# Scaling y two slots later, and a new first batch: rows by eight heads, stacks in two halves

### Which function is being tuned?

```python
B, T, D, H = 16, 512, 256, 16
xn = layernorm(x)
q, k, v = heads(xn @ wq + bq), heads(xn @ wk + bk), heads(xn @ wv + bv)
q, k = rope(q), rope(k)
y = softmax(q @ k.T * 16 ** -0.5) @ v
x = x + merge(y) @ wo + bo
f = layernorm(x)
out = x + int8(f / f_scale) @ int8(rhs / rhs_scale) * f_scale * rhs_scale   # scales: absolute maxima / 127
```

### What does the change do?

`SCALE_Y` goes from slot 26 to 28 of its batch (26 for the last but one), and in a slot `normalise_y` comes after unit E. For batch 0: tables, first biases and weights are laid out by two groups of eight heads (64 rows each), and loaded so; q and k stacks are filled by twice as many DMAs of half the size, the first eight heads first, with a semaphore for each half; the tables, biases and weights are laid out again for the other batches. Part of the first layer norm goes from POOL to VectorE, wq and wk are permuted separately, and TensorE multiplies identity matrices 84 times first. In the ending, the copy of `xqT` comes after the first half of the last layer norm.

```diff
-SCALE_Y = 26
+SCALE_Y = 28
-NEXT_TO_LAST = {LOAD_RES: 12, ...
+NEXT_TO_LAST = {SCALE_Y: 26, LOAD_RES: 12, ...
-ROPE_LOADS, BIAS_LOADS = 16 * 6, 16 * 5
+ROPE_LOADS, BIAS_LOADS = 16 * 12, 16 * 5
+WARM_UPS = 84
@@ SyncE
+            def put_first_parts(which, part, a):
+                stack = (q_stack, k_stack)[which]
+                for g, pair in enumerate(GROUPS):
+                    if pair[which] != part:
+                        continue
+                    for half in range(2):
+                        sp.dma_start(stack[2 * g + half:ROWS:ROWS // HALF, 0, 8 * a:8 * a + 8, :],
+                                     parts[64 * a:64 * a + 64, which, part, half, :]).then_inc(first_stacks[a], 16)
...
             sp.wait_ge(first_rounded, 1)
-            put_parts(0, 0, 0)
+            put_first_parts(0, 0, 0)
             sp.wait_ge(first_rounded, 2)
-            put_parts(0, 0, 1)
+            put_first_parts(0, 1, 0)
             sp.wait_ge(first_rounded, 3)
-            put_parts(0, 1, 0)
+            put_first_parts(1, 0, 0)
             sp.wait_ge(first_rest_q, 2)
-            put_parts(0, 0, 2)
+            put_first_parts(0, 2, 0)
+            put_first_parts(0, 0, 1)
+            put_first_parts(0, 1, 1)
+            put_first_parts(1, 0, 1)
+            put_first_parts(0, 2, 1)
+            sp.wait_ge(first_rope_products, 2)
+            sp.dma_start(cos_sb[:, :], cos).then_inc(tables_again, 16)
+            sp.dma_start(sin_sb[:, :], sin).then_inc(tables_again, 16)
@@ GpSimd
-            scale_and_shift(0, ln1_stats, mv1, ln1, ln1_rstd)
+            pool.wait_ge(first_var, 1)
+            nc.gpsimd.tensor_tensor(ln1[:, 1, :], ln1[:, 0, :], neg_half[:, :], ALU.pow).then_inc(first_rstd, 1)
...
-                    wait(pool, stack_loaded, PER_STACKS * b)
+                    if b == 1:
+                        for a in range(2):
+                            pool.wait_ge(first_stacks[a], PER_STACKS)
+                        pool.wait_ge(tables_again, 16 * 2)
+                    wait(pool, stack_loaded, PER_STACKS * (b - 1))
@@ ScalarE
-            act.dma_start(cos_sb[:, :], cos).then_inc(rope_loaded, 16)
-            act.dma_start(sin_sb[:, :], sin).then_inc(rope_loaded, 16)
+            for table, source in ((cos_sb, cos), (sin_sb, sin)):
+                for a, rows in enumerate(source.rearrange("(d a h) t -> a d h t", a=2, h=8)):
+                    act.dma_start(table[64 * a:64 * a + 64, :], rows).then_inc(rope_loaded, 16)
...
+            act.dma_start(bo_all[:, :], bo.partition_broadcast(P)).then_inc(bias_loaded, 16)
             with nc.allow_non_contiguous_dma(reason="biases of 256 numbers, once"):
                 for n, bias in enumerate((bq, bk)):
                     for half in range(2):
                         act.dma_start(bqk[:, half, n:n + 1],
+                                      bias.rearrange("(h s d) -> s d h", s=2, d=HALF)[half]).then_inc(biases_again, 16)
...
-            put_first_k(1)
+            put_first_k(1, 0)
             act.wait_ge(first_rest_k, 2)
-            put_first_k(2)
+            put_first_k(2, 0)
+            put_first_k(1, 1)
+            put_first_k(2, 1)
+            act.wait_ge(biases_again, 16 * 4)
...
-            act.wait_ge(next_xq_turned, 1)
-            for k in range(KT):
-                last = nc.scalar.copy(xqT[:, k, :], shared[:, :].bitcast(BF16)[:, k * T:(k + 1) * T])
-            last.then_inc(next_xqT, 1)
             act.wait_ge(stored, 16 * (LAST - 1))
             for half in range(2):
                 act.wait_ge(last_ln, half + 1)
...
+                if half == 0:
+                    act.wait_ge(next_xq_turned, 1)
+                    for k in range(KT):
+                        last = nc.scalar.copy(xqT[:, k, :], shared[:, :].bitcast(BF16)[:, k * T:(k + 1) * T])
+                    last.then_inc(next_xqT, 1)
@@ VectorE
+            nc.vector.tensor_scalar(ln1[:, 0, :], mv1[:, :, 1], EPS, 1.0, ALU.add, ALU.mult).then_inc(first_var, 1)
...
+            permute(0, wq_sb)
+            dve.wait_ge(first_rstd, 1)
+            nc.vector.scalar_tensor_tensor(out=ln1[:, 3, :], in0=mv1[:, :, 0], scalar=-1.0, in1=ln1[:, 1, :],
+                                           op0=ALU.mult, op1=ALU.mult).then_inc(first_shift, 1)
...
+            permute(1, wk_sb)
             dve.wait_ge(first_xT, 2)
...
             nc.vector.tensor_tensor(parts[:, 1, 2], k_whole, parts[:, 1, 1], ALU.subtract).then_inc(first_rest_k, 1)
+            permute_again()
...
                 unit(s, C)
-                normalise_y(s)
                 ln1_sums_of(s, 1)
                 unit(s, E)
+                normalise_y(s)
@@ TensorE
+            for _ in range(WARM_UPS):
+                last = nc.tensor.matmul(shared[:, 0:P], ident16[:, :], ident16[:, :], start=True, stop=True)
...
+                pe.wait_ge(wperm_made, which + 1)
...
             pe.wait_ge(stack_ones, 16)
+            pe.wait_ge(wperm_again, 1)
...
-                if h == 0 and pair == 0:
-                    wait(pe, stack_loaded, PER_STACKS * (b + 1))
+                if b == 0 and h % 8 == 0 and pair == 0:
+                    pe.wait_ge(first_stacks[h // 8], PER_STACKS)
+                elif h == 0 and pair == 0:
+                    wait(pe, stack_loaded, PER_STACKS * b)
```

More of the change, by code:

```diff
@@ L65 @@
 LAST = B - 1
-NEXT_TO_LAST = {LOAD_RES: 12, ADD_BO: 15, LN2_REUSE: 27, LN2_FIRST: 28, LN2_SECOND: 29, LN2_APPLY: 30}
+NEXT_TO_LAST = {SCALE_Y: 26, LOAD_RES: 12, ADD_BO: 15, LN2_REUSE: 27, LN2_FIRST: 28, LN2_SECOND: 29, LN2_APPLY: 30}
 NEXT_TO_LAST_WO = [(28, A), (28, E), (29, A), (29, E)]
@@ L143, in build @@
         bqk = sb("bqk", [P, 2, 2])
+        first_bqk = sb("first_bqk", [P, 2, 2])
         bv_all = sb("bv_all", [P, D])
@@ L226, in build @@
         ones16 = probs[:, 2, 1, 0:P].bitcast(BF16)
-        weights_loaded = sem("weights_loaded")
+        weights_loaded = [sem(f"weights_loaded{n}") for n in range(2)]
         rhs_loaded = sem("rhs_loaded")
@@ L232, in build @@
         first_x = [sem(f"first_x{n}") for n in range(TT)]
+        first_var = sem("first_var")
+        first_rstd = sem("first_rstd")
+        first_shift = sem("first_shift")
         first_ln = sem("first_ln")
@@ L260, in build @@
         stack_loaded = sem("stack_loaded")
+        first_stacks = [sem(f"first_stacks{a}") for a in range(2)]
+        tables_again = sem("tables_again")
+        biases_again = sem("biases_again")
+        wperm_again = sem("wperm_again")
         scores_full = sem("scores_full")
@@ L448, in _, with scale_and_shift, normalise @@
             pool.wait_ge(consts_made, CONSTS)
-            def scale_and_shift(b, stats, mv, ln, steps):
+            def scale_and_shift(b, stats, mv, ln, steps, skipped):
                 wait(pool, stats, b + 1)
                 nc.gpsimd.tensor_scalar(ln[:, 0, :], mv[:, :, 1], EPS, 1.0, ALU.add, ALU.mult).then_inc(steps, 1)
-                wait(pool, steps, 4 * b + 1)
+                wait(pool, steps, 4 * (b - skipped) + 1)
                 nc.gpsimd.tensor_tensor(ln[:, 1, :], ln[:, 0, :], neg_half[:, :], ALU.pow).then_inc(steps, 1)
-                wait(pool, steps, 4 * b + 2)
+                wait(pool, steps, 4 * (b - skipped) + 2)
                 nc.gpsimd.tensor_tensor(ln[:, 2, :], mv[:, :, 0], ln[:, 1, :], ALU.mult).then_inc(steps, 1)
-                wait(pool, steps, 4 * b + 3)
+                wait(pool, steps, 4 * (b - skipped) + 3)
                 nc.gpsimd.tensor_scalar(ln[:, 3, :], ln[:, 2, :], -1.0, 1.0, ALU.mult, ALU.mult).then_inc(steps, 1)
-            def normalise(b, stats, mv, ln, steps, source, target, done):
-                scale_and_shift(b, stats, mv, ln, steps)
-                wait(pool, steps, 4 * b + 4)
+            def normalise(b, stats, mv, ln, steps, source, target, done, skipped):
+                scale_and_shift(b, stats, mv, ln, steps, skipped)
+                wait(pool, steps, 4 * (b - skipped) + 4)
                 for n in range(TT):
@@ L475, in _ @@
             nc.gpsimd.tensor_tensor(parts[:, 0, 2], q_whole, parts[:, 0, 1], ALU.subtract).then_inc(first_rest_q, 1)
-            pool.wait_ge(rope_loaded, ROPE_LOADS)
             pool.wait_ge(bias_loaded, BIAS_LOADS)
@@ L489, in slot @@
                 if s == 16 * LAST - 5:
-                    pool.wait_ge(stack_loaded, PER_STACKS * B)
+                    pool.wait_ge(stack_loaded, PER_STACKS * (B - 1))
                     nc.gpsimd.memset(wo_lanes, 0.0).then_inc(lanes_zeroed, 1)
@@ L493, in slot @@
                 if b is not None:
-                    normalise(b, ln2_stats, mv2, ln2, ln2_rstd, residual(b), ffn_rows(b), ln2_done)
+                    normalise(b, ln2_stats, mv2, ln2, ln2_rstd, residual(b), ffn_rows(b), ln2_done, 0)
                 b = batch_after_first(s, LN1_APPLY)
                 if b is not None:
-                    normalise(b, ln1_stats, mv1, ln1, ln1_rstd, xn, xn, ln1_done)
+                    normalise(b, ln1_stats, mv1, ln1, ln1_rstd, xn, xn, ln1_done, 1)
```

(50 more changed lines are left out.)

### Where does the old version spend its time?

The page is one execution under the profiler, slowest core; times in us unless marked ns, Lnnn a source line. Parts: engine busy times, 40 slices in busy tenths (PEclk is TensorE's granted clock), DMA queues, the critical chain, the costliest instruction groups (busy, mean ns, idle before and its releaser), DMA issues.

```text
span 1101.2 us, 16409 instructions
## 1 busy us (share of the span) xinstructions
PE 1037.9 (94%) x5610; PEld 445.5 (40%) x5610; DVE 856.3 (78%) x1202; ACT 752.7 (68%) x1442; POOL 593.9 (54%) x651
## 2 busy tenths in 40 slices
PE   5479999999999999999999999999999999999995
PEld 2234333444444444444444344444444444442333
DVE  5596768788878877877887888787788878778856
ACT  1156777777677777767777776777777677777661
POOL 2371444738376573828557482855748285554141
PEclk9689999999999999999999999999999999999997
DMA  4312042332324233232423323242432323143011
GB/s 129 121 59 77 12 136 59 108 89 82 103 61 129 76 112 97 72 100 67 125 73 117 98 69 97 75 122 70 120 94 75 93 80 115 50 129 95 21 49 39
DMA packets 95077, 96.24 MB, mean 87 GB/s; under 512 B 15250, under 2 KB 90898, under 8 KB 94994
## 3 DMA queue, kind: packets, MB, share of 16 engines
q1 hardware_dynamic: 91682, 92.31, 28.9%
q10 hardware_dynamic: 3312, 2.89, 0.9%
HBM read 27.00 MB, written 8.88 MB: 33 GB/s over the span
## 4 chain that ended last, share of the span: by engine, by line
PE 86%; DVE 9%; POOL 2%; ACT 1%; issue 1%; DMA 0%; SPq 0%; DVEq 0%; POOLq 0%; ACTq 0%
PE y_acc L1180 21%; PE scoresT L1147 20%; PE scores L1162 19%; PE shared L1131 11%; PE shared L1122 10%; DVE rowmax L858 3%; PE shared L1092 2%; DVE yT L916 2%; PE shared L1088 1%; DVE f L841 1%; PE shared L1115 1%; PE scores L1235 1%; PE scores L1068 0%; DMA xn<-in_L_attn_x_dram 0%; ACT parts L580 0%
## 5 line engine op out<-in xcount | busy, mean ns | idle before, releaser
L858 DVE TENSOR_REDUCE rowmax<-scores 128x2 f32<-128x1024 f32 x512 | 615.9, 1218 | 151.4 <-PE scores L1162 149.2
L635 ACT ACTIVATE probs<-scoresT 128x512 f32<-128x512 f32 x1024 | 595.9, 603 | 145.8 <-PE scoresT L1147 130.0
L1147 PE MATMUL scoresT<-q_stack,k_stack 98*128 98x512 bf16 x1024 | 388.9, 383 | 6.4 <-ACT probs L635 5.2
L1162 PE MATMUL scores<-k_stack,q_stack 96*128 96x512 bf16 x1024 | 307.6, 382 | 7.9 <-DVE rowmax L858 7.9
L1180 PE MATMUL y_acc<-probs,v_ones 128*17 128x512 f32 x2016 | 265.3, 598 | 0.0
L1147 PEld LDWEIGHTS scoresT<-q_stack,k_stack 98*128 98x128 bf16 x1024 | 98.4, 97 | 207.6 <-ACT probs L635 142.1
L1162 PEld LDWEIGHTS scores<-k_stack,q_stack 96*128 96x128 bf16 x1024 | 98.3, 99 | 114.8 <-DVE rowmax L858 19.9
L518 POOL TENSOR_TENSOR f<-x,f 128x1024 f32<-128x1024 f32 x14 | 33.5, 2392 | 164.5 <-DVE f L841 164.5
L619 ACT ACTIVATE qk<-shared,bqk 128x256 f32<-128x256 f32 x120 | 57.1, 476 | 85.8 <-PE shared L1122 85.8
L504 POOL TENSOR_SCALAR f<-f,f_inv 128x256 f32<-128x256 f32 x56 | 25.7, 476 | 119.8 <-DVE f_inv L926 119.8
L649 ACT CAST parts<-qk 128x512 bf16<-128x512 f32 x120 | 74.3, 620 | 7.5 <-POOL qk L535 6.1
(11 more groups left out here) (156 smaller groups left out, 938.8 us busy)
## 6 DMA issues: line engine op xcount, KB each, us to landing
q_stack<-parts SPq DMA_DIRECT2D x192, 128.0 KB
k_stack<-parts SPq DMA_DIRECT2D x186, 128.0 KB
xn<-in_L_attn_x_dram SPq DMA_DIRECT2D x16, 512.0 KB, 4.0
y_raw<-y_quad SPq DMA_DIRECT2D x120, 64.0 KB
yT<-recips SPq DMA_DIRECT2D x30, 256.0 KB
x<-in_L_attn_x_dram SPq DMA_DIRECT2D x15, 512.0 KB, 4.2
out_dram<-f SPq DMA_DIRECT2D x14, 512.0 KB, 5.2
q_stack<-maxparts SPq DMA_DIRECT2D x128, 4.0 KB, 2.5
```

What stands on the lines that cost most here:

```text
L635: nc.scalar.activation(probs[:, h % 8, kt, :], scoresT[kt % 2][:, :], ACT.Exp, scale=SCALE).then_inc(exp_done, 1)
L858: nc.vector.tensor_reduce(rowmax[:, g % 2, col:col + 2], scores[pair][:, :, :], AX.X, ALU.max).then_inc(rowmax_done, 1)
L1147: nc.tensor.matmul(scoresT[kt % 2][:, :], k_stack[:, b % 2, h, kt * P:(kt + 1) * P], q_stack[:, b % 2, h, :], start=True, stop=True).then_ ...
L1162: last = nc.tensor.matmul(scores[pair][:, u, :], q_stack[0:ROWS, b % 2, h, qt * P:(qt + 1) * P], k_stack[0:ROWS, b % 2, h, :], start=True, ...
```

### What were the times without the change?

| what | before |
|---|---|
| time, median of 3 | 1104.13 us |
| profiled execution, span | 1102.96 us, 1101.2 us |
| PE, DVE, ACT, POOL busy | 1037.9, 856.3, 752.7, 593.9 us |
| PE busy in 200 to 1000 us | 790.17 of 800 us |
| PE busy in 0 to 40 us | 14.92 of 40 us |
| granted PE clock, 30 to 40 and 40 to 50 us | 0.59 and 0.50 of full speed |
| first layer norm's four POOL steps (L453, L455, L457, L459) | 1.25, 1.03, 0.20, 0.20 us |
| two copies of xqT near the end (L699) | 1.07 us |

### Faster or slower?

New time over old: 0.9942, so faster.

The changed kernel takes 1097.02 us (median of 5 runs, 1094.96 to 1098.44) against 1103.44 us before (5 runs, 1102.28 to 1104.85): 0.9942 of the time, with a 95% interval of 0.9926 to 0.9958, or 6.4 us less. The profiled executions took 1098.44 us after and 1102.96 us before, their spans are 1096.6 and 1101.2 us; the one of after is the slowest of its five.

What follows compares the result with a forecast made beforehand. TensorE was taken to bound the middle, idle about 1% of the time. From 1104.1 us, minus 8.7 (ffn moves' wait) and 1.8 (start), came 1093.6; predicted 1093.5 us, 8 times in 10 between 1089 and 1100 us.

Steps and rivals of the forecast that it cites:

- The wait for the ffn moves: Middle: TensorE's next q matmuls wait twelve times for VectorE to empty the shared ffn bank; all 8.7 us would go.
- With no new wait of that size: Middle: scaling yT later would cause no new wait near 8.7 us, since wo comes five slots later.
- The start: Batch 0 up to batch 1's first statistics: 1.76 us from warmed TensorE, 1.6 off POOL, less 1.6 for copies; leaves 1.8 us.
- Three of the first layer norm's four steps taken off POOL: Start, batch 0's norm: taking three POOL steps off the path gives an estimated 1.6 us.
- The second permutation on VectorE: Start: eight copies permuting the weights again stand on VectorE ahead of batch 1's statistics, costing about 1.6 us.
- The half stacks: Start: bring little, as batch 1's norm and transposes come before the first row scores in TensorE's order.
- The ending's copy: Ending: the moved copy counted as nothing, at most about 1 us.
- The way to end slower: ScalarE's queue held 14 us, SyncE's table reload late, yT's wait only shifted: about 1107 us; slower given 0.05.

### Why was the prediction right, and where it was not?

The time, 1097.0 us, lies inside the forecast of 1093.5 us (1089 to 1100), and on the forecast side. The main cause of the measured 6.4 us is the one forecast: VectorE used to scale yT ahead of the two moves that empty the shared bank of an ffn result, and TensorE waited for the moves. But one step failed, and the term of the start came out otherwise. That the time still fell into the range is in part luck: 10.5 us were forecast to be gained, the failed step gave 6.0 us back, and the middle gave 2.0 us more than forecast.

- **The wait for the ffn moves, forecast to give 8.7 us: right.** It is gone, and the middle gains a little more than the waits, 0.79 us a batch and 10.7 us up to the end of batch 14. With the yT move alone the kernel before gained 9.4 us by there. With all of the change but the yT move, no batch of the middle gained, and the waits for the ffn moves were 10.2 us. With yT left at its old slot but put behind the moves, the gain was 9.7 us up to batch 14's tenth head: the order in the slot is enough. Two slots later but still ahead of the moves was not run.
- **"With no new wait of that size": this step failed.** I looked at who reads yT, the wo matmul five slots later, and not at who waits for it. SyncE's gather of batch 14 writes `y_raw`, which batch 13's scaling reads, so two slots later yT means a later gather; SyncE issues in order, and at the last handover, from batch 14 to batch 15, eleven DMA issues, five of them the gather itself, stand between that wait and the row maxima that TensorE needs for batch 15. TensorE waited 4.0 us and then ran at half clock, 6.03 us in all. With batch 13's yT one slot earlier, and nothing else changed, 0.55 us of it were left and the kernel took 1091.85 us (0.9882 of before, where the change has 0.9942).
- **The start, forecast to give 1.8 us: a term that varies from one execution to the next.** The sum took a warmed TensorE for granted. In the change's profiled execution the granted clock was at its full level for TensorE's transposes, TensorE was idle for 1.72 us ahead of them and 1.61 us behind, and the q multiplies then took 6.43 us, at the half level up to 18.7 us (5.36 us before, and 6.08 us in another execution with the old start); batch 1's statistics began 0.98 us later than before. In three profiled executions of kernels with the same start the clock held, the multiplies took 3.70 us, and the statistics began at 31.1 to 31.3 us, 1.7 to 1.9 us ahead of the 32.99 us of before: there the forecast sum is met, though in part by things that it left out and that cancel: the transposes took 1.41 us and not 1.94, against the table load two points below. By the first exponential those are 2.1 to 3.7 us ahead. Without the warm-ups the kernel took 1099.27 us.
- **Three of the first layer norm's four steps taken off POOL, forecast to give 1.6 us inside that sum: nearly right.** From the start of VectorE's means and variances to the start of the normalised x it took 3.53 us before and 2.06 to 2.07 us in all six executions with the new start, 1.5 us less.
- **ScalarE's table load was left out of the sum.** ScalarE's first DMA issues grew from ten to 16, and the load of its table for the exponentials, which comes behind them, started at 11.0 to 11.2 us in all six, not at 7.26 us. ScalarE's half of the copy of xnT could only start at 12.41 to 12.63 us. In the five with warm-ups that was 0.6 to 1.1 us behind VectorE's half (0.2 us ahead of it before), and TensorE sat idle for 1.35 to 1.84 us ahead of the q multiplies (0.55 us before). What a table load ahead of these issues would give was not run.
- **The second permutation on VectorE, forecast to cost 1.6 us: nearly right**, 1.40 us, ahead of batch 1's statistics in every execution. **The half stacks, forecast to bring little: the trace agrees**, since in TensorE's order the first row scores come right behind batch 1's q matmuls, with no DMA wait between. The half stacks were not run alone.
- **The ending's copy, counted as nothing, at most 1 us:** behind the last exponential the end is 0.67 to 0.69 us shorter in all six executions with the moved copy, and no shorter in the one without it.
- **The way to end slower** that I gave, that ScalarE's issues cost the same for half the bytes and hold its queue for 14 us, did not come. Its twelve half-size issues took 9.12 us, 0.76 us each where the whole ones took 1.15, and were over at 40.5 us, ahead of the copy at 41.45 us.

The parts don't add up: the yT move alone gained 3.8 us, all the rest alone lost 2.2 us by the medians (1.0015 of before, 0.9999 to 1.003), and both together gained 6.4. The rest alone had VectorE waiting four times, 6.7 us in all, for the spread of the reciprocals, for which slot 26 left too little time and slot 28 left enough. So the two slots are worth something, if not for the ffn moves; their price is the last handover. Why the spread's DMAs land later with the new start is open.

### What carries over to other kernels?

When an instruction is moved later, list all that waits for it, also those that wait to overwrite its inputs, and follow each such wait down the queue that holds it: what stands behind it in order is late too, even when it has nothing to do with it. Where a wait of one engine goes away, look first at the order of the instructions in the slot; a move by whole slots can bring costs of its own. Don't count on work that warms TensorE where idle time stands between it and the work that it is for: the same warm-up gave 3.70 us in three executions, 5.40 and 6.43 us in two others. And an engine that issues DMAs does its own work behind them in program order: list what more issues put back, as here the table load.

### What did the runs show of the hardware?

The same 84 warm-ups took 6.16 us in one execution and 7.27 to 7.50 us in four others, as the granted clock rose to its full level 5.0 us after the start of the span in the one and 7.4 to 7.9 us after it in the others. In the one where it rose early they ended early, TensorE was idle for 1.72 us and not 0.24 to 0.74 us before the transposes, and the granted clock was back at its half level (1.2 GHz, 0.50 from 12 to 13 us) by 12 us. So the shorter warm-up was followed by the slower multiplies; that the longer idle time is the reason was not tested, and in the execution with 0.24 us the multiplies still took 5.40 us.

The Trainium skill, "TensorE: Matmul & The Clock Gate", section "What's actually happening", says that the number of slow matmuls at a kernel's start changes from run to run; these executions agree, with 26 of the warm-ups at the slow spacing (about 107 ns from one start to the next) in one and 47 to 52 in the others.

A wait on a semaphore held everything behind it on SyncE: 10.3 us for batch 13's yT at the last handover. The Trainium skill, "DMA: Bandwidth & Descriptors", section "Anatomy of one DMA — SWDGE (gpsimd) path", says that DMA engines do not wait on semaphores and that the issuing sequencer does, before dispatch; the trace agrees, with the row maxima issued at 1005.28 us, though VectorE had them ready at 1000.5 us.

The median time from issue to landing of the 16 KB write of the reciprocals was 1.8 us before, 2.0 us with the yT move alone, 2.8 us in the changed kernel and 2.3 to 2.4 us in its five variants. The spread behind it, 256 KB, took about 8 us from issue to use at one place (982.08 to 990.07 us, with batch 13's yT at slot 26).
